# Moving the top-value subtraction and the weights' low halves between engines, with a new order on all four

## The chip, the cores and the metric

One core of a Trainium2 chip runs the kernel. The metric is the device time of one execution in microseconds (us); the kernel before took 276.75 us, the median of 3 runs (276.48 to 278.96).

## What is computed

One layer over 2048 tokens of width 256: a latent attention and a gated feed-forward network (FFN) whose weights come from a table of 16 values, each behind a layer norm, each normed again and added to the residual.

```python
x = layernorm(hidden); Q = x @ Wq.T + bq; V = x @ Wv.T + bv
logits = Q_head . latent_head / 4                 # 16 heads, 64 latents each
top, at = top_k(logits, 4)                        # only the 4 largest count
attn = softmax(top) @ latent[at] + V
x1 = hidden + layernorm(attn @ Wo.T + bo)
h = silu(n @ lut[gate_idx].T) * (n @ lut[up_idx].T)      # n = layernorm(x1), 688 inner values
out = x1 + layernorm(h @ lut[down_idx].T)
```

## The kernel before

**Tiles.** The tokens go in G = 8 groups of 256 (two halves t = 0, 1 of 128 tokens). Everything stays in SBUF, results of the matmuls in PSUM. The order of all work is written out by hand: each engine has a list of calls such as `top(3, 0, 2)`, helper functions issue the instructions, and semaphores tie the five lists together. An engine never overtakes its own list, so one call that waits holds all that stands behind it.

**Two halves of a number.** Products have to be as exact as float32, while TensorE's operands are rounded (type fp32r). So each operand is kept as a high half (the rounded value) and a low half (the rest), and `split3` makes three matmuls of each product. For a value in PSUM the high half is a copy by ScalarE (ACT). The low half is made in one of two ways:
- TensorE (PE) adds minus the high half to the same PSUM place (`take_off`, one matmul with a negative identity, 512 columns), and ACT copies what is left: `x_rest` with `xT_lo`, `q_rest` with `q_lo`, `attn_rest` with `attn_lo`.
- VectorE (DVE) subtracts the high half from PSUM directly (`low`, `biased_low`): `rT_lo`, and `ffn_weights_lo` for the FFN weights.

**FFN weights.** They are looked up in 9 pieces of up to 512 columns. Per piece, ACT turns the indices into bf16 (`convert`), DVE makes four one-hot tiles (`one_hot(i, s)`, tile `hot`), PE multiplies each with the table (`look_up(i, s)`, 12 matmuls) into one of the two banks GU0 and GU1, ACT copies the high half (`ffn_weights_hi`, tile `fhi`) and DVE makes the low half (`ffn_weights_lo`, tile `flo`). Only then may the piece after next use the bank. `centre_down` (DVE) takes the mean of the last pieces. The first `gate_up` waits for all nine. In the middle of these look-ups stands the attention of groups 0 to 2.

**Attention of a group.** norm (POOL) -> transpose (PE) -> halves -> `q` (PE) -> halves -> `logits` (PE, copied by ACT into `lg`, a row per head of 64 values and 4 large ones that fill it up to 68) -> `top` (DVE, MAX8 per head, four calls of four heads: `m8` holds the 4 large fillers and then the 4 largest) -> `mark` (DVE, MATCH_REPLACE per head writes a marker where a top value stands, tile `marked`), `shift_top` (DVE, L1159: the 4 top values minus the largest, tile `e4`), `shift` (POOL, L1700: all 64 minus the largest, tile `pr`) -> `top_exps`, `exps` (ACT) -> `sums`, `reciprocals` (DVE) -> `scale_exps` (POOL, L1707) -> `probs` (DVE, L1174: marker equal, times the scaled exponential) -> `turn_probs`, `weigh`, `attn_out` (PE) -> squares (ACT), `rstds` (POOL), `add_attn` (DVE).

**FFN of a group.** Six chunks f: `gate_up` (PE, 12 matmuls of 256 columns) -> `tanh` (ACT) -> `gate`, `hidden` (DVE, L1181, L1189) -> `h_hi` (ACT) -> `h_lo` (POOL, L1714) -> `down` (PE); then squares, `rstds`, `add_down` (DVE) and the store. From group 2 on the lists interleave the attention of group g + 3 or so with the FFN of group g.

Of the kernel before, what the change touches and what calls it, by code (L numbers as in the profile page):

```python
# [5 lines left out]
F32 = mybir.dt.float32  # L6
# [3 lines left out]
ALU = mybir.AluOpType  # L10
# [3 lines left out]
P = 128  # L14
T = 2048
D = 256
H = 16
HD = D // H
L = 64
# [35 lines left out]
def build(nc, x_d, wq_d, bq_d, wv_d, bv_d, wo_d, bo_d, lb_d, lw_d, lut_d, idx_d, out_d):  # L55
    ctx = ExitStack()
    with ctx:
# [67 lines left out]
        marked = [sb(f"marked{t}", [P, H, LROW]) for t in range(NT)]  # L125
# [49 lines left out]
        s_fhi = sem("ffn_weights_hi_made")  # L175
        s_flo = sem("ffn_weights_lo_made")
# [26 lines left out]
        s_pr = sem("probs")  # L203
# [89 lines left out]
        def _(pe):  # L293
# [65 lines left out]
            def turn_probs(g, t):  # L359
                pe.wait_ge(s_pr, NT * g + t + 1)  # L360
# [87 lines left out]

            pe.wait_ge(s_id, 2)
            turn_x(0)  # L450
            x_rest(0)
            look_up(0, 0)
            q(0)
            look_up(0, 1)
            q_rest(0)
            look_up(0, 2)
            look_up(0, 3)
            logits(0, 0)
            logits(0, 1)
            look_up(1, 0)  # L460
            turn_x(1)
            look_up(1, 1)
            look_up(1, 2)
            x_rest(1)
            look_up(1, 3)
            q(1)
            v(0)
# [4 lines left out]
            look_up(2, 0)  # L472
            look_up(2, 1)
            look_up(2, 2)
            turn_x(2)
            look_up(2, 3)
            look_up(3, 0)
            look_up(3, 1)
            look_up(3, 2)
            look_up(3, 3)  # L480
            turn_probs(0, 1)
            look_up(4, 0)
            look_up(4, 1)
            weigh(0)
            look_up(4, 2)
            look_up(4, 3)
            x_rest(2)
            attn_rest(0)
            look_up(5, 0)
            look_up(5, 1)  # L490
            q(2)
            look_up(5, 2)
            attn_out(0)
            q_rest(2)
            look_up(5, 3)
            look_up(6, 0)
            look_up(6, 1)
            logits(2, 0)
            logits(2, 1)
            look_up(6, 2)  # L500
            turn_probs(1, 0)
            look_up(6, 3)
            look_up(7, 0)
            turn_residual(0)
            look_up(7, 1)
            turn_x(3)
            v(1)
            look_up(7, 2)
            look_up(7, 3)
            turn_probs(1, 1)  # L510
            weigh(1)
            look_up(8, 0)
            look_up(8, 1)
            look_up(8, 2)
            x_rest(3)
            look_up(8, 3)
            attn_rest(1)
            q(3)
            attn_out(1)
            q_rest(3)  # L520
            gate_up(0, 0)
            gate_up(0, 1)
            logits(3, 0)
            gate_up(0, 2)
            logits(3, 1)
            down(0, 0)
            gate_up(0, 3)
            turn_probs(2, 0)
            turn_residual(1)
            down(0, 1)  # L530
            gate_up(0, 4)
            turn_x(4)
            v(2)
            gate_up(0, 5)
            down(0, 2)
            gate_up(1, 0)
            turn_probs(2, 1)
            down(0, 3)
            gate_up(1, 1)
            weigh(2)  # L540
            down(0, 4)
            gate_up(1, 2)
            attn_rest(2)
            x_rest(4)
            down(0, 5)
            gate_up(1, 3)
            q(4)
            attn_out(2)
            q_rest(4)
            down(1, 0)  # L550
            gate_up(1, 4)
            logits(4, 0)
            down(1, 1)
            logits(4, 1)
            turn_probs(3, 0)
            gate_up(1, 5)
            down(1, 2)
            down(1, 3)
            turn_residual(2)
            turn_probs(3, 1)  # L560
            turn_x(5)
            down(1, 4)
            v(3)
            gate_up(2, 0)
            weigh(3)
            down(1, 5)
            gate_up(2, 1)
            attn_rest(3)
            x_rest(5)
            gate_up(2, 2)  # L570
            attn_out(3)
            q(5)
            gate_up(2, 3)
            q_rest(5)
            gate_up(2, 4)
            logits(5, 0)
            down(2, 0)
            logits(5, 1)
            down(2, 1)
            turn_residual(3)  # L580
            turn_probs(4, 0)
            gate_up(2, 5)
            turn_probs(4, 1)
            turn_x(6)
            v(4)
            down(2, 2)
# [4 lines left out]
            x_rest(6)  # L591
            down(2, 4)
            gate_up(3, 1)
            q(6)
            attn_out(4)
            q_rest(6)
            down(2, 5)
            gate_up(3, 2)
            logits(6, 0)
            gate_up(3, 3)  # L600
            turn_probs(5, 0)
            logits(6, 1)
            down(3, 0)
            turn_x(7)
            down(3, 1)
            turn_residual(4)
            turn_probs(5, 1)
            down(3, 2)
            gate_up(3, 4)
            v(5)  # L610
            down(3, 3)
            weigh(5)
            gate_up(3, 5)
            down(3, 4)
            x_rest(7)
            attn_rest(5)
            gate_up(4, 0)
            q(7)
            attn_out(5)
            q_rest(7)  # L620
            down(3, 5)
            gate_up(4, 1)
            logits(7, 0)
            gate_up(4, 2)
            logits(7, 1)
            turn_probs(6, 0)
            turn_residual(5)
            turn_probs(6, 1)
            down(4, 0)
            gate_up(4, 3)  # L630
            v(6)
            down(4, 1)
            weigh(6)
            down(4, 2)
            gate_up(4, 4)
            attn_rest(6)
            down(4, 3)
            turn_probs(7, 0)
            attn_out(6)
            gate_up(4, 5)  # L640
            gate_up(5, 0)
            gate_up(5, 1)
            down(4, 4)
            gate_up(5, 2)
            turn_probs(7, 1)
            down(4, 5)
            turn_residual(6)
            gate_up(5, 3)
            gate_up(5, 4)
            v(7)  # L650
            down(5, 0)
            weigh(7)
            down(5, 1)
            gate_up(5, 5)
            attn_rest(7)
            down(5, 2)
            gate_up(6, 0)
            down(5, 3)
# [5 lines left out]
            gate_up(6, 3)  # L664
            gate_up(6, 4)
            turn_residual(7)
            down(6, 0)
            gate_up(6, 5)
            down(6, 1)
            gate_up(7, 0)  # L670
            down(6, 2)
            gate_up(7, 1)
            down(6, 3)
            gate_up(7, 2)
            down(6, 4)
            gate_up(7, 3)
            down(6, 5)
            gate_up(7, 4)
            gate_up(7, 5)
            down(7, 0)  # L680
# [7 lines left out]
        def _(act):  # L688
            def first_part(dst, src, done):
                return act.activation(dst, src, ACT.Copy).then_inc(done, 1)  # L690

# [33 lines left out]
            def top_exps(g, t):  # L725
                act.wait_ge(s_e4, NT * g + t + 1)
                act.activation(w4[t][:, :, :], e4[t][:, :, :], ACT.Exp, scale=HD ** -0.5).then_inc(s_w4, 1)
# [99 lines left out]
            xT_hi(0)  # L827
            xT_lo(0)
            convert(0)
            wq_hi()  # L830
            blocks_hi()
            q_hi(0)
            q_lo(0)
            ffn_weights_hi(0)
            convert(1)
            logits(0, 0)
            logits(0, 1)
            xT_hi(1)
            convert(2)
            ffn_weights_hi(1)  # L840
            xT_lo(1)
            wv_hi()
            top_exps(0, 0)
            exps(0, 0)
            q_hi(1)
            q_lo(1)
            logits(1, 0)
            convert(3)
            wo_hi()
            probs_turned(0, 0)  # L850
            convert(4)
            ffn_weights_hi(2)
            exps(0, 1)
            top_exps(0, 1)
            logits(1, 1)
            convert(5)
            ffn_weights_hi(3)
            probs_turned(0, 1)
            xT_hi(2)
            attn_hi(0)  # L860
            convert(6)
            ffn_weights_hi(4)
            exps(1, 0)
            xT_lo(2)
            top_exps(1, 0)
            attn_lo(0)
            q_hi(2)
            convert(7)
            squares_attn(0)
            q_lo(2)  # L870
            ffn_weights_hi(5)
            logits(2, 0)
            squares_residual(0)
            convert(8)
            probs_turned(1, 0)
            rT_hi(0)
            top_exps(1, 1)
            exps(1, 1)
            logits(2, 1)
            ffn_weights_hi(6)  # L880
            probs_turned(1, 1)
            ffn_weights_hi(7)
            xT_hi(3)
            attn_hi(1)
            xT_lo(3)
            attn_lo(1)
            ffn_weights_hi(8)
            q_hi(3)
            exps(2, 0)
            squares_attn(1)  # L890
            q_lo(3)
            top_exps(2, 0)
            tanh(0, 0)
            tanh(0, 1)
            h_hi(0, 0)
            logits(3, 0)
            squares_residual(1)
            tanh(0, 2)
            h_hi(0, 1)
            h_hi(0, 2)  # L900
            tanh(0, 3)
            top_exps(2, 1)
            probs_turned(2, 0)
            rT_hi(1)
            exps(2, 1)
            h_hi(0, 3)
            tanh(0, 4)
            logits(3, 1)
            h_hi(0, 4)
            tanh(0, 5)  # L910
            tanh(1, 0)
            h_hi(0, 5)
            probs_turned(2, 1)
            h_hi(1, 0)
            top_exps(3, 0)
            tanh(1, 1)
            exps(3, 0)
            xT_hi(4)
            attn_hi(2)
            h_hi(1, 1)  # L920
            tanh(1, 2)
            attn_lo(2)
            xT_lo(4)
            squares_down(0)
            h_hi(1, 2)
            tanh(1, 3)
            q_hi(4)
            h_hi(1, 3)
            squares_attn(2)
            q_lo(4)  # L930
# [993 lines left out]
```

## Time and profile before

| | |
|---|---|
| median of 3 runs | 276.75 us (276.48 to 278.96) |
| the profiled execution | 278.7 us |
| its span in the trace | 276.9 us |
| busy: PE, DVE, ACT, POOL | 228.5, 224.5, 167.7, 154.4 us |
| mean granted TensorE clock | 0.951 of full speed |

The span is what the trace covers, from the first to the last instruction; 1.8 us of the execution lie outside it. Busy times are sums over recorded instructions. Records of instructions that follow one another on DVE overlap by some 0.08 us, those of matmuls by more than half, so for the room that an instruction takes on its engine one compares the starts of two neighbours.

### The profile page before, as it was taken

How to read it: one execution, taken by the hardware profiler on the slowest of the kernel's cores; microseconds unless marked ns; L12 is line 12 of the kernel's file. 1: busy time of each engine (PE TensorE's matmuls, PEld its weight loads, DVE VectorE, ACT ScalarE, POOL GpSimd, SP SyncE). 2: the span in 40 equal slices, each digit the busy share in tenths (PEclk: the TensorE clock that was granted, in tenths of full speed). 3: DMA queues.
4: the chain of work that ended last, by engine and by line, in shares of the span. 5: the costliest groups of instructions: out<-in, count | busy, mean ns of one | idle time of the engine just before them, and what ended most of it. 6: DMA issues, size and time to landing. Idle time of an engine off the chain costs nothing.

```text
span 276.9 us, 6188 instructions
## 1 busy us (share of the span) xinstructions
PE 228.5 (83%) x2088; PEld 189.6 (68%) x2088; DVE 224.5 (81%) x1094; ACT 167.7 (61%) x373; POOL 154.4 (56%) x181
## 2 busy tenths in 40 slices
PE   0397663487987799998979999989899999999982
PEld 0163531033643499988878988979798898898981
DVE  4347999999998989989999999889979995336341
ACT  1539663547764576757677876684678385545441
POOL 6130543413547038977786797486677669238351
PEclk9999977559999799999999999999999999999997
DMA  7999998602000000000100000010001000101011
GB/s 167 237 211 274 247 220 185 153 22 57 0 4 2 0 2 2 2 0 0 41 1 2 25 14 2 4 38 2 2 0 40 0 5 0 40 0 38 4 38 38
DMA packets 8100, 14.69 MB, mean 53 GB/s; under 512 B 1283, under 2 KB 7045, under 8 KB 7045
## 3 DMA queue, kind: packets, MB, share of 16 engines
q1 hardware_dynamic: 8068, 14.30, 21.8%
q8 instruction: 16, 0.26, 0.4%
q14 instruction: 16, 0.12, 0.2%
HBM read 12.20 MB, written 2.10 MB: 52 GB/s over the span
## 4 chain that ended last, share of the span: by engine, by line
DVE 34%; PE 30%; POOL 16%; ACT 10%; issue 8%; DMA 1%; POOLq 0%; DVEq 0%; ACTq 0%
DVE marked L1153 10%; DVE m L1144 5%; DVE hot L1197 5%; PE GU L444 4%; POOL pr L1707 4%; DVE e L1159 3%; PE GU L297 3%; PE GU L299 3%; PE GU L298 3%; POOL rn L1682 2%; PE Y L297 2%; POOL hlo L1714 2%; ACT rep L789 2%; PE X L384 2%; ACT squares_r L750 2%
## 5 line engine op out<-in xcount | busy, mean ns | idle before, releaser
L1153 DVE MATCH_REPLACE8 marked<-m,lg 128x68 f32<-128x68 f32 x256 | 51.5, 210 | 0.0
L297 PE MATMUL GU<-rThi,fhi 128*128 128x256 f32 x176 | 50.5, 287 | 1.0 <-DVE gates L1189 1.0
L298 PE MATMUL GU<-rTlo,fhi 128*128 128x256 f32 x176 | 49.5, 281 | 0.0
L299 PE MATMUL GU<-rThi,flo 128*128 128x256 f32 x176 | 49.4, 281 | 0.0
L1714 POOL TENSOR_TENSOR hlo<-gates,hhi 128x256 fp32r<-128x256 f32 (+1 forms) x48 | 36.7, 768 | 22.4 <-ACT hhi L690 22.3
L1700 POOL TENSOR_TENSOR pr<-lg,m 128x1024 f32<-128x1024 f32 x16 | 31.4, 1963 | 28.7 <-DVE m L1144 27.4
L444 PE MATMUL GU<-hot,pick 128*32 128x512 bf16 (+1 forms) x432 | 33.2, 443 | 16.9 <-DVE hot L1197 16.9
L1707 POOL TENSOR_TENSOR pr<-pr,r 128x1024 f32<-128x1024 f32 x16 | 31.2, 1948 | 23.3 <-DVE r L1169 22.8
L1144 DVE MAX8 m<-lg 128x8 f32<-128x68 f32 x256 | 38.0, 214 | 0.4 <-ACT lg L718 0.4
L297 PEld LDWEIGHTS GU<-rThi,fhi 128*128 128x128 f32 x176 | 33.2, 188 | 2.3 <-DVE gates L1189 1.8
L444 PEld LDWEIGHTS GU<-hot,pick 128*32 128x32 bf16 x432 | 11.4, 109 | 33.6 <-DVE hot L1197 17.1
L298 PEld LDWEIGHTS GU<-rTlo,fhi 128*128 128x128 f32 x176 | 33.1, 188 | 0.2
L299 PEld LDWEIGHTS GU<-rThi,flo 128*128 128x128 f32 x176 | 33.2, 188 | 0.0
L1197 DVE TENSOR_SCALAR hot<-rep 128x2048 bf16<-128x2048 bf16 (+1 forms) x36 | 26.8, 750 | 5.3 <-ACT rep L789 5.3
L297 PE MATMUL Y<-fhi,hhi 128*128 128x256 f32 x96 | 29.2, 304 | 2.4 <-POOL hlo L1714 1.5
L690 ACT ACTIVATE hhi<-gates 128x256 fp32r<-128x256 f32 (+1 forms) x48 | 20.0, 417 | 17.0 <-DVE gates L1189 16.8
L1181 DVE SCALAR_TENSOR_TENSOR gates<-gates,GU 128x256 f32<-128x256 f32 (+1 forms) x48 | 19.7, 410 | 12.5 <-ACT gates L774 12.2
L774 ACT ACTIVATE gates<-GU 128x256 f32<-128x256 f32 (+1 forms) x48 | 18.3, 381 | 16.3 <-PE GU L299 16.0
L298 PE MATMUL Y<-flo,hhi 128*128 128x256 f32 x96 | 27.0, 282 | 0.0
L299 PE MATMUL Y<-fhi,hlo 128*128 128x256 f32 x96 | 27.0, 281 | 0.0
L1174 DVE SCALAR_TENSOR_TENSOR pr<-marked,pr 128x1024 f32<-128x1024 f32 x16 | 22.5, 1406 | 2.4 <-POOL pr L1707 2.1
L1189 DVE TENSOR_TENSOR gates<-gates,GU 128x256 f32<-128x256 f32 (+1 forms) x48 | 19.8, 412 | 4.4 <-POOL hlo L1714 3.7
(126 smaller groups left out, 621.8 us busy)
## 6 DMA issues: line engine op xcount, KB each, us to landing
idx<-idx_in SPq DMA_DIRECT2D x32, 256.0 KB, 10.6
out<-idx SPq DMA_DIRECT2D x8, 256.0 KB, 2.1
x<-x_in SPq DMA_DIRECT2D x1, 1024.0 KB, 17.8
x<-x_in SPq DMA_DIRECT2D x2, 256.0 KB, 5.1
x<-x_in SPq DMA_DIRECT2D x1, 512.0 KB, 14.1
idx<-idx_in SPq DMA_DIRECT2D x4, 128.0 KB, 3.0
pT<-wq_in SPq DMA_DIRECT2D x1, 256.0 KB, 6.5
pT<-lb_in SPq DMA_DIRECT2D x1, 256.0 KB, 6.9
```

What stands on the lines that cost most here:

```text
L297: pe.matmul(out, lh, rh, start=first, stop=False, skip_group_check=True)
L298: pe.matmul(out, lh, rl, start=False, stop=False, skip_group_check=True)
L299: return pe.matmul(out, ll, rh, start=False, stop=last, skip_group_check=True)
L444: last = pe.matmul(bank_of(i)[b * RB:(b + 1) * RB, 0:w], pick[:, s, p, :], hot[:, s, b, 0:w], start=s == 0 and p == 0, stop=s == STEPS - 1 ...
L690: return act.activation(dst, src, ACT.Copy).then_inc(done, 1)
L1144: last = dve.max(m8[t][:, h, :], lg[t][:, h, :])
L1153: last = dve.match_replace(marked[t][:, h, :], m8[t][:, h, :], lg[t][:, h, :], MARK)
L1174: dve.scalar_tensor_tensor(pr[t][:, :, :], marked[t][:, :, 0:L], MARK, pr[t][:, :, :], ALU.is_equal, ALU.mult).then_inc(s_pr, 1)
L1197: dve.tensor_scalar(hot[:, s, :, 0:w], rep[i % 2][:, :, 0:w], float(NB * s), None, ALU.is_equal)\
L1700: pool.tensor_tensor(pr[t][:, :, :], lg[t][:, :, 0:L], m8[t][:, :, K_TOP:K_TOP + 1].broadcast_to([P, H, L]), ALU.subtract)\
L1707: pool.tensor_tensor(pr[t][:, :, :], pr[t][:, :, :], r4[t][:, :].rearrange("p (h a) -> p h a", a=1).broadcast_to([P, H, L]), ALU.mult)\
L1714: pool.tensor_tensor(hlo[0:rows, f, :], h32[0:rows, f % 2, :], hhi[0:rows, f, :].bitcast(F32), ALU.subtract).then_inc(s_hlo, 1)
```

## The change

- **`shift_top` goes from DVE to POOL**, ahead of `shift` of the same tile.
- **The low halves of the FFN weights** go from DVE's subtraction to PE and ACT: `weights_rest(i)` is one `take_off` on the bank, `ffn_weights_lo(i)` a copy by ACT (two with a bias where the piece holds parts of the down matrix).
- **For groups 5, 6 and 7** the low halves of x, q and attention go the other way: `x_rest`, `q_rest` and `attn_rest` are no longer called, nor `xT_lo`, `q_lo`, `attn_lo` of ACT; DVE makes them.
- `mark` works on 64 columns, not 68, and `marked` is that wide. `probs` raises one semaphore per half t.
- **All four lists are in a new order.** SP's list is the same.

```diff
-            def ffn_weights_lo(i):                 # on DVE
-                dve.wait_ge(s_fhi, i + 1)
-                if cut:
-                    last = dve.tensor_tensor(flo[:, a:a + cut], bank_of(i)[:, 0:cut], fhi[:, a:a + cut].bitcast(F32),
-                                             ALU.subtract)
...
+            def weights_rest(i):                   # on PE
+                a, w = PIECES[i]
+                if i == 0:
+                    pe.wait_ge(s_neg, 1)
+                if i + 1 == NP:
+                    pe.wait_ge(s_pad, 1)
+                pe.wait_ge(s_fhi, i + 1)
+                take_off(bank_of(i)[:, 0:w], fhi[:, a:a + w], s_fng)
...
+            def ffn_weights_lo(i):                 # on ACT
+                act.wait_ge(s_fng, i + 1)
+                if cut:
+                    last = act.activation(flo[:, a:a + cut], bank_of(i)[:, 0:cut], ACT.Copy)
+                for f, lo in blocks:
+                    last = act.activation(flo[0:rows, a + lo:a + lo + D], bank_of(i)[0:rows, lo:lo + D], ACT.Identity,
+                                          bias=nm_d[0:rows, f:f + 1])
+                last.then_inc(s_flo, 1)
...
+            def xT_lo(g):                          # on DVE, groups 5 to 7
+                dve.wait_ge(s_xThi, g + 1)
+                low(xTlo[:, g % 2, :, :], XT, xThi[:, g % 2, :, :], s_xTlo)
+            def q_lo(g):
+                dve.wait_ge(s_qhi, g + 1)
+                for m in range(KC):
+                    last = biased_low(qlo[:, m, :], Q[:, m, :], bqv[:, 0, m:m + 1], qhi[:, m, :])
+                last.then_inc(s_qlo, 1)
...
-                    last = dve.match_replace(marked[t][:, h, :], m8[t][:, h, :], lg[t][:, h, :], MARK)
+                    last = dve.match_replace(marked[t][:, h, :], m8[t][:, h, :], lg[t][:, h, 0:L], MARK)
...
+            def shift_top(g, t):                   # on POOL, was on DVE
+                pool.wait_ge(s_top, NT * g + t + 1)
+                after(pool, s_w4, NT * (g - 1) + t + 1)
+                pool.tensor_tensor(e4[t][:, :, :], m8[t][:, :, K_TOP:2 * K_TOP],
+                                   m8[t][:, :, K_TOP:K_TOP + 1].broadcast_to([P, H, K_TOP]), ALU.subtract)\
+                    .then_inc(s_e4, 1)
...
 # one place of PE's list
-            look_up(5, 0)
-            look_up(5, 1)
+            weights_rest(2)
+            attn_out(0)
```

The order of DVE's list before, where the look-ups of pieces 4 and 5 stand (`hot` is a one-hot tile, `m8_0` and `marked0` belong to half 0 of group 1, `m8_1` to half 1):

```order
L1144 MAX m8_0<-lg0 128x8 x4
L1197 TENSOR_SCALAR hot<-rep1 128x2048
L1153 MATCH_REPLACE marked0<-m8_0,lg0 128x68 x4
L1159 TENSOR_TENSOR e4_0<-m8_0 128x64
L1153 MATCH_REPLACE marked0<-m8_0,lg0 128x68 x4
L1197 TENSOR_SCALAR hot<-rep1 128x2048
L1153 MATCH_REPLACE marked0<-m8_0,lg0 128x68 x4
L1217 TENSOR_TENSOR flo<-GU0,fhi 128x512
L1153 MATCH_REPLACE marked0<-m8_0,lg0 128x68 x4
```

And DVE's list after, at the end of group 1's `top` and the start of the dense look-ups (piece 2 on):

```order
L1209 SCALAR_TENSOR_TENSOR pr1<-marked1,pr1 128x1024
L1183 MAX m8_1<-lg1 128x8 x4
L1232 TENSOR_SCALAR hot<-rep0 128x2048
L1199 TENSOR_REDUCE s4_0<-w4_0 128x16
L1183 MAX m8_1<-lg1 128x8 x4
L1204 RECIPROCAL r4_0<-s4_0 128x16
L1183 MAX m8_1<-lg1 128x8 x4
L1232 TENSOR_SCALAR hot<-rep0 128x2048
L1183 MAX m8_1<-lg1 128x8 x4
L1232 TENSOR_SCALAR hot<-rep0 128x2048
```

The rows of `e4` and `flo` are gone from DVE, and all of group 0's attention and the `top` of group 1 stand ahead of the second one-hot tile of piece 2; before, that tile was made when only the first half of group 0 was through.

POOL's list before, where the attention of groups 1 and 2 meets the first FFN chunks (`pr0<-lg0,m8_0` is `shift`, `pr0<-pr0,r4_0` is `scale_exps`, `hlo` is `h_lo`):

```order
L1700 TENSOR_TENSOR pr0<-lg0,m8_0 128x1024
L1673 TENSOR_SCALAR ve_a<-ss_a 128x2
L1676 TENSOR_TENSOR rstd_a<-ve_a,half 128x2
L1707 TENSOR_TENSOR pr0<-pr0,r4_0 128x1024
L1714 TENSOR_TENSOR hlo<-gates,hhi 128x256
L1673 TENSOR_SCALAR ve_r<-ss_r 128x2
```

And after, at the same group:

```order
L1713 TENSOR_TENSOR e4_0<-m8_0 128x64
L1706 TENSOR_TENSOR pr0<-lg0,m8_0 128x1024
L1720 TENSOR_TENSOR pr0<-pr0,r4_0 128x1024
L1679 TENSOR_SCALAR ve_a<-ss_a 128x2
L1682 TENSOR_TENSOR rstd_a<-ve_a,half 128x2
L1713 TENSOR_TENSOR e4_1<-m8_1 128x64
L1706 TENSOR_TENSOR pr1<-lg1,m8_1 128x1024
L1679 TENSOR_SCALAR ve_r<-ss_r 128x2
```

Each `shift` has the small `e4` subtraction ahead of it, and the second `shift` of group 2 now stands ahead of the first `h_lo`.

## Rows read from the trace of the kernel before

**Rows 1.** The page: the chain that ended last, by engine.
```profile
DVE 34%; PE 30%; POOL 16%; ACT 10%; issue 8%; DMA 1%; POOLq 0%; DVEq 0%; ACTq 0%
```

**Rows 2.** Windows by stage: length, busy PE, PEld, DVE, ACT, POOL; clock, DMA, GB/s.
```profile
0.00:24.00 24.00, 11.07 (x98) 6.73 (x102) 10.83 (x39) 10.75 (x14) 7.59 (x23) 1.00 0.95 217
24.00:103.40 79.40, 57.54 (x624) 34.24 (x615) 76.32 (x357) 48.56 (x82) 30.64 (x25) 0.85 0.40 90
103.40:226.60 123.20, 116.72 (x1015) 107.28 (x1015) 116.26 (x652) 85.54 (x208) 91.64 (x96) 1.00 0.03 10
226.60:276.90 50.30, 43.17 (x361) 41.39 (x359) 21.12 (x50) 22.88 (x70) 24.48 (x38) 0.97 0.07 22
```

**Rows 3.** Waits between 24.00 and 103.40 us: who waited for whom.
```profile
POOL pr L1700 <- DVE m L1144: 25.1, 3, 9.2
```

**Rows 4.** Groups: shift_top and the weights' low halves; after the last bar the idle before.
```profile
L1159 DVE TENSOR_TENSOR e<-m 128x64 f32<-128x64 f32 x16 | 12.7, 797 | 0.0
L1217 DVE TENSOR_TENSOR flo<-GU,fhi 128x512 fp32r<-128x512 f32 (+1 forms) x6 | 3.8, 630 | 3.8 <-ACT fhi L799 3.8
L1096 DVE SCALAR_TENSOR_TENSOR flo<-GU,nm_d,fhi 128x256 fp32r<-128x256 f32 (+1 forms) x6 | 2.7, 476 | 0.2 <-ACT fhi L801 0.2
```

**Rows 5.** Windows of shift_top's tile e alone, up to and behind gate(0,0): DVE, ACT.
```profile
0.00:103.40 103.40, 4.49 (x5) 1.31 (x5) 0.88 0.53 119
103.40:226.60 123.20, 8.26 (x11) 2.83 (x11) 1.00 0.03 10
```

**Rows 6.** Timeline at three places: start us, us, engine, line, operation.
```profile
48.78 1.94 POOL L1700 TENSOR_TENSOR pr<-lg,m 128x1024 f32<-128x1024 f32 x1
49.15 1.65 DVE L1159 TENSOR_TENSOR e<-m 128x64 f32<-128x64 f32 x1
...
54.21 1.90 POOL L1707 TENSOR_TENSOR pr<-pr,r 128x1024 f32<-128x1024 f32 x1 [3.50 <-DVE r L1169]
54.53 2.13 DVE L1197 TENSOR_SCALAR hot<-rep 128x2048 bf16<-128x2048 bf16 x1
...
57.12 0.67 DVE L1197 TENSOR_SCALAR hot<-rep 128x2048 bf16<-128x2048 bf16 x1
...
82.05 0.21 DVE L1159 TENSOR_TENSOR e<-m 128x64 f32<-128x64 f32 x1
82.18 0.08 DVE L1153 MATCH_VALUE_LOAD marked<-m,lg 128x8 f32 x1
```

**Rows 7.** Chain that ended last, in order of time: start, us, what.
```profile
40.08 0.53 DVE m L1144 x4
...
52.19 0.80 DVE marked L1153 x4
...
76.59 0.92 PE LP L355 x12
...
137.17 0.88 DVE x L1119 x2
...
142.57 0.87 PE LP L364 x8
```

**Rows 8.** Groups by form: what the moved work costs on POOL, PE, ACT and DVE.
```profile
L1700 POOL TENSOR_TENSOR pr<-lg,m 128x1024 f32<-128x1024 f32 x16 | 31.4, 1963 | 28.7 <-DVE m L1144 27.4 <-PE LP L364 1.2
L1714 POOL TENSOR_TENSOR hlo<-gates,hhi 128x256 fp32r<-128x256 f32 x40 | 30.9, 776 | 15.4 <-ACT hhi L690 15.4
L1093 DVE TENSOR_TENSOR rTlo<-X,rThi 128x512 fp32r<-128x512 f32 x8 | 5.5, 685 | 1.9 <-ACT rThi L690 1.9
L690 ACT ACTIVATE xTlo<-LP 128x512 fp32r<-128x512 f32 x8 | 4.9, 607 | 3.3 <-PE LP L311 3.3
L311 PE MATMUL LP<-xThi,neg 128*128 128x512 f32 x8 | 3.9, 482 | 0.8 <-ACT xThi L690 0.8
```

**Rows 9.** Windows in the look-up stage, with the granted clock.
```profile
34.00:62.00 28.00, 16.16 (x148) 7.39 (x152) 27.70 (x111) 13.56 (x15) 10.00 (x9) 0.64 0.67 147
62.00:90.00 28.00, 22.63 (x285) 13.04 (x277) 26.70 (x117) 18.19 (x33) 14.05 (x12) 0.99 0.07 17
```

More of the change, by code:

```diff
@@ L202, in build @@
         s_sc = sem("exps_scaled")
-        s_pr = sem("probs")
+        s_pr = [sem(f"probs_{t}") for t in range(NT)]
         s_pT = sem("pT_in_psum")
@@ L856, in _ @@
-            convert(5)
-            ffn_weights_hi(3)
-            probs_turned(0, 1)
             xT_hi(2)
             attn_hi(0)
-            convert(6)
[L862 to L874, printed above, removed]
+            ffn_weights_hi(2)
@@ L875, in _ @@
+            top_exps(1, 1)
+            attn_lo(0)
+            ffn_weights_lo(2)
+            xT_lo(2)
+            exps(1, 1)
+            squares_attn(0)
+            q_hi(2)
+            convert(5)
+            squares_residual(0)
+            ffn_weights_hi(3)
+            q_lo(2)
+            ffn_weights_lo(3)
+            logits(2, 0)
+            convert(6)
             probs_turned(1, 0)
             rT_hi(0)
-            top_exps(1, 1)
-            exps(1, 1)
+            ffn_weights_hi(4)
@@ L1493, in _ @@
+            q_lo(5)
+            mark(4, 1, 3)
+            probs(4, 1)
             gate(2, 1)
-            mark(4, 1, 0)
+            add_attn(3)
+            top(5, 0, 0)
             hidden(2, 1)
-            gate(2, 2)
-            shift_top(4, 1)
-            hidden(2, 2)
-            mark(4, 1, 1)
-            sums(4, 1)
-            mark(4, 1, 2)
-            reciprocals(4, 1)
-            mark(4, 1, 3)
-            add_down(1)
-            add_attn(3)
-            gate(2, 3)
-            probs(4, 1)
@@ L1508, in _ @@
-            hidden(2, 3)
-            gate(2, 4)
-            hidden(2, 4)
-            top(5, 0, 0)
             top(5, 0, 1)
@@ L1557, in _ @@
             mark(6, 0, 2)
-            reciprocals(6, 0)
             mark(6, 0, 3)
-            top(6, 1, 0)
-            gate(3, 4)
-            top(6, 1, 1)
-            hidden(3, 4)
-            top(6, 1, 2)
+            xT_lo(7)
+            attn_lo(5)
+            gate(4, 0)
             probs(6, 0)
-            top(6, 1, 3)
+            hidden(4, 0)
             mark(6, 1, 0)
-            gate(3, 5)
-            shift_top(6, 1)
-            hidden(3, 5)
+            q_lo(7)
             mark(6, 1, 1)
-            sums(6, 1)
@@ L1599, in _ @@
-            hidden(4, 3)
-            top(7, 1, 1)
-            probs(7, 0)
-            top(7, 1, 2)
             top(7, 1, 3)
             gate(4, 4)
+            mark(7, 0, 0)
+            sums(7, 1)
+            hidden(4, 4)
+            reciprocals(7, 1)
+            mark(7, 0, 1)
+            mark(7, 0, 2)
+            attn_lo(6)
+            mark(7, 0, 3)
+            gate(4, 5)
+            probs(7, 0)
+            hidden(4, 5)
             mark(7, 1, 0)
-            hidden(4, 4)
-            shift_top(7, 1)
```

978 lines of the change are left out of this document (496 added, 482 removed).

## The prediction

> **What bounds the kernel now.** I read the chain that ended last first: 34% of it is DVE, 30% PE, 16% POOL [rows 1]. So no engine bounds the whole program; the question is which one bounds which stage. I therefore cut the span at two places that every engine passes in the same state of the work: where DVE begins gate(0,0), the first FFN chunk (103.4 us), and where it begins gate(5,0) (226.6 us). The windows between them [rows 2] tell it:
> - 0 to 24 us, start: nobody is busy half the time; loads, first norm, first look-ups.
> - 24 to 103.4 us, look-ups with the attention of groups 0 to 2 (stage A): DVE busy 76.3 of 79.4 us, 96%. PE 57.5, ACT 48.6, POOL 30.6. DVE sets the pace.
> - 103.4 to 226.6 us, attention beside FFN (stage B): PE 116.7 of 123.2 (95%), DVE 116.3 (94%). Two engines near their limit.
> - 226.6 to 276.9 us, the last three groups' FFN (tail): PE 43.2 of 50.3, DVE 21.1. PE and the latency of a chunk.
>
> The waits of stage A say the same from the other side: POOL's `shift` waits 25.1 us for DVE's MAX8, in three waits [rows 3]. So what leaves DVE in stage A shortens the program nearly one to one, what leaves it in stage B only as far as PE can follow, and in the tail DVE has room.
>
> **What shift_top really costs.** Its 16 instructions take 12.7 us on DVE, 797 ns each, for 64 elements [rows 4]. The timeline shows why: at 48.78 us POOL starts `shift` for 1.94 us, to 50.72; at 49.15 DVE starts shift_top, for 1.65 us, to 50.80. At 82.05 it meets no such POOL instruction and takes 0.21, of which 0.08 overlap with the next (82.05 to 82.18 between the starts) [rows 6]. DVE thus stands still until POOL is through. The same happens to a one-hot tile: 2.13 us against 0.67, beside POOL's 1.90 us that began at 54.21 [rows 6]. The Trainium skill has this as a rule: in "SBUF — State Buffer", section "SBUF: two separate sides", VectorE and GpSimd share a port pair as an exclusive lock, for VectorE instructions with two SBUF inputs or in a two-port mode. By that rule, the trace agrees (shift_top ends with POOL's instruction to 0.1 us), the stalls need not vanish with shift_top; this is rival 3.
>
> **Stage A, on DVE.** Times between starts, that is a duration less 0.08 us of overlap.
> - shift_top: the five of stage A take 4.49 us [rows 5], less 5 x 0.08: 4.1 us gone.
> - Low halves of the weights: 3.8 + 2.7 us in 12 instructions [rows 4], less 12 x 0.08: 5.5 us gone.
> - Narrower `mark`: 64 of 68 columns, and a MATCH_REPLACE with its load takes 0.80/4 = 0.20 us [rows 7]; at most 4/68 of that, 12 ns, on 256 of them: 3 us, at least nothing. I take 1 us in all, 0.3 of it here.
> - Moved in ahead of gate(0,0) by the new order: two calls `top` (8 MAX8, 2 x 0.53), add_attn(1) 0.88 [rows 7], one reciprocal (some 0.15): 2.1 us more.
>
> Sum on DVE: -4.1 - 5.5 - 0.3 + 2.1 = -7.8 us. Around it three smaller terms. DVE sat idle 3.8 us in one wait for the first piece's high half [rows 4]; that wait was ahead of flo(0) and leaves with it, while the next one-hot tile waits for ACT's second `convert`, which now stands two calls earlier. I take 2 us of it: -2. Against it, the new order puts one-hot tiles or `probs` right beside POOL's `shift` in at least three places of stage A (behind the `top` of group 1's two halves and of group 2's first), and each such meeting costs up to 2.13 - 0.67 = 1.5 us [rows 6]; before, some stood so too. I take +2. And a bank is now free one step later: take_off 0.48 and ACT's copy 0.61 against DVE's 0.63 to 0.69 [rows 4, 8], some 0.4 us and two hand-overs, on 9 pieces with two banks in turn. PE and ACT carry 9 x 0.48 = 4.3 and about 9 x 0.6 = 5.5 us more, on 57.5 and 48.6 of 79.4 us [rows 2]: both still have room. I take +0.8. Stage A and the start: -7.8 - 2 + 2 + 0.8 = **-7.0 us**.
>
> **Stage B.** DVE: the other 11 shift_top 8.26 us [rows 5] less 0.9 = -7.4; the 2.1 us that went ahead of gate(0,0); two `mark` calls (1.6) and one add_attn (0.9) that now stand behind gate(5,0): -2.5; narrower marks -0.7. New: three xT_lo at 0.60 (a duration of 0.685 like rTlo's [rows 8], less 0.08), three q_lo and two attn_lo of two instructions of 0.476 [rows 4], 0.78 us each: +5.7. Sum -7.0 us. PE: it loses eight take_offs, 8 x 0.48 = 3.8 us at most and half of that by the room they take, two `logits` (0.92 each, now in stage A) and one turn_probs (0.87, now in the tail) [rows 7]: -4.6 to -6.5 us. Since PE and DVE are equally loaded, the stage can shorten by no more than the smaller of the two. ACT, 85.5 of 123.2 us, loses eight calls of 0.6 to 0.9 and is no hindrance. I take **-4.5 us**.
>
> POOL gets 16 times the shift_top. From 776 ns for 256 elements and 1963 for 1024 [rows 8] a straight line gives 0.48 us for 64; the bounds are 0.21 (DVE undisturbed) and 0.78 (four times the elements): 3.4 to 12.5 us in all, 7.7 by the line. The Trainium skill speaks against such a move: "GPSIMD Engine Reference", section "4.1 Engine selection", wants elementwise work on VectorE, as GpSimd takes about twice as long with two inputs; by it an instruction would be 0.42 us, within my bounds. POOL is busy 91.6 of 123.2 us in stage B. Behind the waiting shift_top stand `shift` and then `h_lo`, for which PE's `down` and DVE's `hidden` wait; but `shift` waited for the same `top` before, so only its 0.48 us is added, while `top_exps` can start without DVE's stall. I set this even.
>
> **Tail.** DVE gets 3.3 us more on 21.1 of 50.3, PE loses one take_off and gains one turn_probs: 0.
>
> **Sum.** -7.0 - 4.5 = -11.5 us. The profiled execution took 278.7 us, 1.8 of them outside its span; it would become 267.2. It lies 1.95 us above the median of the runs, so a median of 276.75 becomes **265.3 us**. Own range 262 to 269: the narrower marks between 0 and -3 us, the new meetings with POOL 0 to +4.5, the start 0 to -3.8. Chance 0.50.
>
> **Rivals.**
> 1. *PE holds stage B.* PE is at 95%, and what it loses came from places where it waited. Then only stage A's 7.0 count: 269.8 us. Against it: DVE at 94% must be the releaser in much of that stage. 0.15.
> 2. *More than the sum.* The lists are planned anew around the lighter DVE, and the idle time of both stages shrinks: PE has 6.5 us in stage B and 7.1 in the tail [rows 2]. With half of that: -11.5 - 6.8 = -18.3, 258.5 us. 0.17.
> 3. *The stalls only move.* 12.75 us less 16 x 0.21 = 9.4 us of shift_top's time was waiting for POOL. If one-hot tiles, `probs` and the like take these stalls over, 9.4 come back: 276.75 - 2.1 = 274.7 us. Against it: after `top` there often stands `mark`, which runs beside POOL's `shift` undisturbed (0.80 for four). 0.12.
> 4. *Slower: PE's clock.* In 34 to 62 us PE is busy 16.2 of 28 us and is granted 0.64 of full speed, so mostly the lower level, 1.2 GHz; in 62 to 90, busy 22.6, it has 0.99 [rows 9]. The new order makes DVE do all of group 0 and the `top` of group 1, some 25 us, with only one one-hot tile in between, so PE gets idler first, and then comes a dense stretch of look-ups with 27 tiles. PE has some 40 of stage A's 57.5 us [rows 2] still before it there. If it did all that at 1.2 GHz it would need 80 us where DVE needs some 40. The point of decision: once more than 11.5 us of PE's work are done at half speed beyond what happens now, and nothing hides it, the gain is gone; with half of it at the low level 20 us are added, 276.75 - 11.5 + 20 = 285.3 us. Against it: once the look-ups are dense PE is busy, and then it got its clock back before. 0.06.
>
> **The numbers.** A measurement of this kernel tells about 1% (2.8 us) from no change, so faster means below 274.0 and slower above 279.5. The forecast, rivals 1 and 2 are faster, 0.82, and of rival 3 a sixth: 0.84. Same: the rest of rival 3: 0.10. Slower: rival 4: 0.06. For the range I take rival 2 in at 258 and most of rival 3 at 275.
>
> **What would show it right or wrong.** In the changed kernel's profile: DVE busy 212 us, not 224.5; no DVE row for e; POOL rows for it at about 0.5 us; gate(0,0) at 96 and gate(5,0) at 215 us, with some 50 us behind it. If gate(0,0) is still beyond 100, stage A has a new bound: look at PE's granted clock between 30 and 60 us and at the longest one-hot tiles. If stage B still takes 123 us, PE holds it. The forecast is wrong if the time is above 270 or below 261.

## The result, and the profile after

The changed kernel takes 260.27 us, the median of 4 runs (259.64 to 260.66); the kernel before took 277.86 us over 4 runs, the three shown above and one beside them. The ratio is 0.9366, with a 95% interval of 0.9303 to 0.9429: 6.3% faster. (Three of the twenty executions of e9 and e10 below ran in a slower state; the ratios leave them out.) The profiled execution took 259.64 us with a span of 257.9, against 278.7 and 276.9: 19 us between the two executions that the profiles show, 17.6 between the medians. The forecast was 265.3 us, inside a range of 258 to 275; it took 11.5 us off a median of 276.75, and 17.6 came off.

The same three cuts as in [rows 2], now at 96.0 and 208.6 us, where gate(0,0) and gate(5,0) start (busy PE, PEld, DVE, ACT, POOL; then clock, DMA, GB/s):

```profile
0.00:24.00 24.00, 9.83 (x90) 5.11 (x90) 11.16 (x40) 9.79 (x13) 7.99 (x23) 1.00 0.95 229
24.00:96.00 72.00, 59.69 (x667) 37.86 (x660) 67.83 (x350) 55.73 (x100) 37.74 (x33) 0.93 0.41 95
96.00:208.60 112.60, 110.53 (x977) 103.11 (x976) 110.26 (x625) 78.58 (x189) 89.05 (x104) 1.00 0.03 11
208.60:257.90 49.30, 43.41 (x368) 42.11 (x366) 24.27 (x69) 23.24 (x69) 22.49 (x39) 0.99 0.07 22
```

| | before | after | difference | forecast |
|---|---|---|---|---|
| start and stage A (look-ups) | 103.4 | 96.0 | -7.4 | -7.0 |
| stage B (attention beside FFN) | 123.2 | 112.6 | -10.6 | -4.5 |
| tail | 50.3 | 49.3 | -1.0 | 0 |

Stage A came out near its forecast. Stage B gave more than twice its term. In it PE is now busy for 110.5 of 112.6 us, where [rows 2] had 116.7 of 123.2: 6.2 us of work went and 4.4 us of idle time too. On DVE it is 6.0 us of work and 4.6 of idle (116.3 of 123.2 against 110.3 of 112.6). Both engines are at 98%.

The page's engines, and its chain that ended last (against 34% DVE and 30% PE in [rows 1]):

```profile
PE 223.5 (87%) x2088; PEld 188.2 (73%) x2088; DVE 213.5 (83%) x1081; ACT 167.3 (65%) x370; POOL 157.3 (61%) x197
...
PE 61%; DVE 18%; ACT 8%; issue 5%; POOL 4%; DMA 2%; SPq 1%; POOLq 0%; DVEq 0%; ACTq 0%
```

Most of the chain is now PE's. And the groups that answer to [rows 4] and [rows 8]:

```profile
L1193 DVE MATCH_REPLACE8 marked<-m,lg 128x64 f32<-128x64 f32 x256 | 50.4, 207 | 0.0
L1706 POOL TENSOR_TENSOR pr<-lg,m 128x1024 f32<-128x1024 f32 x16 | 31.0, 1940 | 0.0
L1232 DVE TENSOR_SCALAR hot<-rep 128x2048 bf16<-128x2048 bf16 (+1 forms) x36 | 26.0, 730 | 9.9 <-ACT rep L812 9.9
L1713 POOL TENSOR_TENSOR e<-m 128x64 f32<-128x64 f32 x16 | 6.3, 396 | 24.1 <-DVE m L1183 24.0
```

shift_top costs POOL 396 ns in the mean, 6.3 us in all, where the line gave 480 and 7.7. Half of the 16 take 294 ns or less, and one takes 1193 (least, median, longest in the view of the tile):

```profile
L1713 POOL TENSOR_TENSOR e<-m x16: 284/294/1193, 27.0 to 199.8; 128x64 f32<-128x64 f32 x16
```

The longest started 0.16 us behind a `probs` of DVE that took 1.20 us. `mark` got 1.1 us cheaper in all (51.5 to 50.4); the forecast took 1. The long wait for MAX8, on `shift` in [rows 3], has moved to the instruction that now stands ahead of it.

### The profile page after: what moved, and what is told of

It reads as the page before. It is cut to its first block, busy times and chain, and to the rows that moved or that the text cites. A ratio compares the mean times of both kernels' runs of the same rounds, so it can differ in the third digit from the quotient of the medians.

```text
span 257.9 us, 6246 instructions
## 1 busy us (share of the span) xinstructions
PE 223.5 (87%) x2088; PEld 188.2 (73%) x2088; DVE 213.5 (83%) x1081; ACT 167.3 (65%) x370; POOL 157.3 (61%) x197
## 3 DMA queue, kind: packets, MB, share of 16 engines
q1 hardware_dynamic: 8068, 14.30, 22.5%
## 4 chain that ended last, share of the span: by engine, by line
PE 61%; DVE 18%; ACT 8%; issue 5%; POOL 4%; DMA 2%; SPq 1%; POOLq 0%; DVEq 0%; ACTq 0%
PE GU L298 7%; PE GU L300 6%; PE GU L299 6%; PE GU L445 5%; DVE m L1183 5%; PE Y L298 4%; DVE marked L1193 4%; PE LP L356 4%; PE Y L299 3%; PE Y L300 3%; PE LP L365 3%; PE X L298 3%; PE X L300 3%; PE X L299 3%; DMA idx<-idx_in 2%
## 5 line engine op out<-in xcount | busy, mean ns | idle before, releaser
L1193 DVE MATCH_REPLACE8 marked<-m,lg 128x64 f32<-128x64 f32 x256 | 50.4, 207 | 0.0
L1720 POOL TENSOR_TENSOR pr<-pr,r 128x1024 f32<-128x1024 f32 x16 | 32.6, 2039 | 9.5 <-ACT pr L745 7.3
L1232 DVE TENSOR_SCALAR hot<-rep 128x2048 bf16<-128x2048 bf16 (+1 forms) x36 | 26.0, 730 | 9.9 <-ACT rep L812 9.9
L445 PE MATMUL GU<-hot,pick 128*32 128x512 bf16 (+1 forms) x432 | 28.5, 390 | 3.4 <-DVE hot L1232 3.3
L797 ACT ACTIVATE gates<-GU 128x256 f32<-128x256 f32 (+1 forms) x48 | 18.2, 381 | 17.6 <-PE GU L300 17.3
L1209 DVE SCALAR_TENSOR_TENSOR pr<-marked,pr 128x1024 f32<-128x1024 f32 x16 | 23.6, 1474 | 0.3
L445 PEld LDWEIGHTS GU<-hot,pick 128*32 128x32 bf16 x432 | 9.8, 98 | 15.5 <-issue 8.0
L1713 POOL TENSOR_TENSOR e<-m 128x64 f32<-128x64 f32 x16 | 6.3, 396 | 24.1 <-DVE m L1183 24.0
```

Of the source, the lines that this page charges most:

```text
L445: last = pe.matmul(bank_of(i)[b * RB:(b + 1) * RB, 0:w], pick[:, s, p, :], hot[:, s, b, 0:w], start=s == 0 and p == 0, stop=s == STEPS - 1 ...
L1193: last = dve.match_replace(marked[t][:, h, :], m8[t][:, h, :], lg[t][:, h, 0:L], MARK)
L1209: dve.scalar_tensor_tensor(pr[t][:, :, :], marked[t][:, :, :], MARK, pr[t][:, :, :], ALU.is_equal, ALU.mult).then_inc(s_pr[t], 1)
L1232: dve.tensor_scalar(hot[:, s, :, 0:w], rep[i % 2][:, :, 0:w], float(NB * s), None, ALU.is_equal)\
L1720: pool.tensor_tensor(pr[t][:, :, :], pr[t][:, :, :], r4[t][:, :].rearrange("p (h a) -> p h a", a=1).broadcast_to([P, H, L]), ALU.mult)\
```

## The experiments

Four questions: is it POOL's lock that made shift_top dear; what is each move worth by itself; does it need the new order; and where do stage B's extra 6 us come from. All times are medians, and each ratio stands against runs of the kernel before on the same chip (their medians lay between 276.9 and 278.7 us). Where gate(0,0) starts, how long stage B takes and how long the tail behind it are read from the one profiled execution of each run, cut as above. "Lock theory" in what follows is the reading of [rows 6]: DVE stands still because POOL's `shift` has begun.

| run | time us | ratio to before (95%) | gate(0,0) | stage B | tail |
|---|---|---|---|---|---|
| before | 277.86 | | 103.4 | 123.2 | 50.3 |
| changed | 260.27 | 0.937 (0.930 to 0.943) | 96.0 | 112.5 | 49.3 |
| e1 shift_top directly behind top | 273.29 | 0.982 (0.978 to 0.985) | 102.0 | 119.2 | 50.4 |
| e2 shift_top on POOL, old order | 272.34 | 0.979 (0.974 to 0.985) | 100.1 | 119.4 | 50.3 |
| e3 e2 + weights' move and narrower `mark`, old order | 283.25 | 1.019 (1.014 to 1.023) | 111.9 | 119.2 | 50.3 |
| e4 new order until the FFN | 268.21 | 0.965 (0.960 to 0.970) | 96.1 | 119.4 | 50.3 |
| e5 changed, late lows back | 272.57 | 0.982 (0.977 to 0.986) | 96.8 | 123.4 | 50.6 |
| e6 changed, shift_top on DVE at once | 270.91 | 0.977 (0.972 to 0.982) | 106.9 | 112.8 | 49.3 |
| e7 the same, one call later | 269.67 | 0.973 (0.967 to 0.979) | 100.1 | 116.7 | 49.2 |
| e8 changed, weights' lows on DVE | 264.11 | 0.952 (0.947 to 0.957) | 100.0 | 112.5 | 49.3 |
| e9 e2 + late lows on DVE | 280.15 | 1.006 (1.002 to 1.009) | 99.6 | 126.6 | 49.9 |
| e10 e4 + late lows on DVE | 276.39 | 0.994 (0.990 to 0.997) | 96.0 | 126.7 | 50.0 |
| e11 changed, group 4's lows too | 261.22 | 0.938 (0.932 to 0.943) | 97.1 | 113.3 | 49.3 |
| e12 e5 with room for PE and ACT | 266.60 | 0.958 (0.955 to 0.962) | 96.1 | 117.3 | 51.4 |

**e1, shift_top on DVE, directly behind the last MAX8.** It moves up by one to five calls in DVE's list of the kernel before; the first of the 16 places:

```diff
             top(0, 0, 3)
+            shift_top(0, 0)
             mark(0, 0, 0)
-            shift_top(0, 0)
```

> The kernel before, with one edit: shift_top stays on DVE but stands directly behind the last MAX8 of its tile, not one mark call later. Lock theory (DVE stood still because POOL's shift had begun): DVE now issues it before POOL has seen the semaphore, so its 16 rows fall from 0.80 us to some 0.2 to 0.3 each, DVE loses 8 to 9 us of busy time, and the time falls by 5 to 8 us, to 270 to 273. Rival (the operation itself is slow on DVE, or the stall only passes to a neighbour): rows stay near 0.8 or others grow by the same amount, and the time stays within 2 us of before.

273.3 us, 0.3 beyond the slow edge of what the lock theory gave. Its row, beside [rows 4]'s 797 ns:

```profile
L1159 DVE TENSOR_TENSOR e<-m 128x64 f32<-128x64 f32 x16 | 4.7, 292 | 0.5
```

The same instruction on the same engine costs 292 ns instead of 797, by its place alone. That settles what made it dear: what POOL was doing when it started, not the operation. 8 us left DVE's rows of it, some 5 us came out at the end; the one-hot rows rose from 750 to 809 ns (x36, 2.1 us), so a part of the stall did pass on.

**e2, shift_top on POOL in the old order.** The changed kernel's function, with a call ahead of each `shift`:

```diff
+            shift_top(0, 0)                        # on POOL
             shift(0, 0)
```

> The kernel before in its old order, only shift_top moved to POOL, ahead of shift. If the moves carry the gain: DVE loses 12 us busy, POOL gains 6, and the time falls by 6 to 9 us, to 269 to 272. If the new order carries it: the freed time is lost again in waits, and the time falls by 3 us at most.

272.3 us, some 6 us less: this move works without a new order, at the low end of the first branch. gate(0,0) moves by 3.3 us and stage B by 3.8. The one-hot rows rose here too, from 750 to 786 ns (x36, 1.3 us). In stage B it matters little which engine makes the subtraction, as e1 and e2 take 119.2 and 119.4 us; in stage A POOL is better by 1.9 us.

**e3, all moves but the late ones, old order.** e2 with the narrower `mark` and nine calls each on PE and ACT, two of them:

```diff
+            weights_rest(0)                        # PE, one call behind look_up(0, 3)
...
+            ffn_weights_lo(0)                      # ACT, one call behind ffn_weights_hi(0)
```

> The kernel before in its old order, with shift_top on POOL, the narrower mark and the weights' low halves on PE and ACT (each take_off and copy put in one call behind the last look-up and the high half); low halves of the late groups as before. By the sum of the prediction (moves count): gate(0,0) at 96 to 98 us and a time of 266 to 269. If the order is needed to turn the moves into time: 271 to 275, with gate(0,0) beyond 99.

Neither: 283.3 us, slower than before. Stage B is that of e2, all of the loss lies ahead of gate(0,0), 11.8 us behind e2's. The waits of PE from 30 to 108 us:

```profile
PE GU L445 <- DVE hot L1232: 8.0, 6, 2.5
PE GU L312 <- ACT fhi L833: 4.7, 3, 2.4
...
PE GU L312 <- ACT fhi L831: 2.2, 1, 2.2
```

L312 is the take_off. It waits 6.9 us for the high half by ACT, and the look-ups and transposes behind it wait along. The same move that frees DVE stops PE, where the lists leave no room for it. For pieces 6 and 7 the call stands further on in PE's list. The take_off's waits are not the whole loss. From 24 us to gate(0,0), e2 and then e3 (columns as above):

```profile
24.00:100.10 76.10, 55.90 (x628) 33.44 (x629) 74.09 (x352) 48.98 (x83) 31.73 (x30) 0.89 0.41 91
24.00:111.90 87.90, 64.20 (x622) 38.85 (x623) 68.29 (x341) 53.05 (x93) 30.69 (x30) 0.83 0.35 80
```

PE is also busy 8.3 us longer there, for nine take_offs (0.48 us each in [rows 8]) on top of the same work, and its granted clock is 0.83 against 0.89. How much of the 11.8 us is this clock and how much the waits stays open, and only this one placement of the calls was run.

**e4, the new order up to the first FFN chunk, the old one behind.**

```diff
             gate_up(0, 2)                          # PE's list
+            down(0, 0)                             # old order; what already ran is left out
+            gate_up(0, 3)
             turn_probs(2, 0)
             turn_residual(1)
-            down(0, 0)
```

> The changed kernel up to the first FFN chunk, behind it the calls in the old order (shift_top on POOL ahead of shift), and the late groups' low halves on PE and ACT as before. gate(0,0) at 96 us as in the changed kernel. From there to gate(5,0) it took 123.2 us before and 112.6 after. If the new order closed the gaps of this stage: 116 to 120 us, a time of 265 to 269. If the moves did it, with the late low halves worth little: 113 to 114.5 us, a time of 261 to 263.

268.2 us, gate(0,0) at 96.1 and stage B 119.4: as the first branch had it (the new order closes stage B's gaps). So stage A is complete in this kernel, and 7 us of stage B's gain are not in shift_top, the weights or the narrower mark, but in stage B's new order together with the late low halves.

**e5, the late low halves back on PE and ACT in the changed kernel.** Nine calls each, with every copy of ACT one call behind its high half:

```diff
+            x_rest(5)                              # PE
             q(5)
...
-            xT_lo(5)                               # DVE
```

> The changed kernel with the low halves of groups 5, 6 and 7 (x, q, attention) back on PE and ACT; nothing else moved. Stage B was 123.2 us before, 119.3 with the moved shift_top in the old order, 112.5 in the changed kernel. If the new order closed the last 7 us: stage B stays at 112 to 114 and the time at 260 to 263 (ratio 0.937 to 0.946). If the shorter chain of the late groups did it: stage B 116 to 119, time 264 to 268 (0.950 to 0.963).

272.6 us, stage B 123.4, worse than either branch. DVE's gates wait 13.0 us for ACT's tanh in stage B:

```profile
DVE gates L1234 <- ACT gates L806: 13.0, 8, 3.7
...
ACT qlo L725 <- PE LP L312: 7.3, 3, 3.4
```

ACT stands at `q_lo` for PE's take_off, 7.3 us, and tanh is queued behind it. This measures my placement as much as the move; e12 mends that.

**e6 and e7, shift_top back on DVE in the changed kernel**, directly behind the last MAX8, or one call later:

```diff
             top(0, 0, 3)
+            shift_top(0, 0)                        # e6
             one_hot(2, 0)
+            shift_top(0, 0)                        # e7
```

> The changed kernel with shift_top back on DVE, directly behind the last MAX8 of its tile. Lock theory: it slips in before POOL's shift, 0.2 to 0.3 us each, so DVE pays some 2 to 3 us more and POOL 6 less; the time lies within 2 us of the changed kernel's 260.3, possibly below it (259 to 262). Rival (any work back on DVE costs its full old price): +12 us busy on DVE, 266 to 270.

> As the run before, but shift_top stands one call later on DVE, when POOL's shift has begun, as in the kernel before. Lock theory: its rows are 0.8 us and more, DVE busy 8 to 12 us above the changed kernel's 213.5, time 265 to 270. Rival (place on DVE doesn't matter): same as the run with shift_top directly behind.

In stage B both came as the lock theory has it: e6 equals the changed kernel (112.8), e7 with the stalls is 3.9 us longer (116.7), as before and e1 are 4.0 apart. e7's time lies inside the lock theory's range; its gate(0,0) is 4.0 us later than in the changed kernel. e6's 270.9 us lies outside both of its branches: in stage A it is the worse one, which neither theory had, with gate(0,0) at 106.9 and DVE busy for 220.4 us, 6.9 more than in the changed kernel instead of 2 to 3. The timeline of e6 and then of the changed kernel, at the same place of DVE's list:

```profile
25.90 2.19 DVE L1183 MAX8 m<-lg 128x8 f32<-128x68 f32 x16 [0.40 <-ACT lg L740]
28.12 0.23 DVE L1199 TENSOR_TENSOR e<-m 128x64 f32<-128x64 f32 x1
28.18 1.97 POOL L1728 TENSOR_TENSOR pr<-lg,m 128x1024 f32<-128x1024 f32 x1 [9.28 <-DVE m L1183]
28.27 2.43 DVE L1238 TENSOR_SCALAR hot<-rep 128x2048 bf16<-128x2048 bf16 x1
```

```profile
24.70 2.19 DVE L1183 MAX8 m<-lg 128x8 f32<-128x68 f32 x16 [0.40 <-ACT lg L740]
26.80 0.68 DVE L1232 TENSOR_SCALAR hot<-rep 128x2048 bf16<-128x2048 bf16 x1
26.97 0.66 POOL L1713 TENSOR_TENSOR e<-m 128x64 f32<-128x64 f32 x1 [8.39 <-DVE m L1183]
27.59 1.93 POOL L1706 TENSOR_TENSOR pr<-lg,m 128x1024 f32<-128x1024 f32 x1
```

In the changed kernel the one-hot tile starts at once behind the last MAX8, and POOL's small instruction has to wait for it (0.66 us instead of 0.29). In e6 the small instruction goes first, POOL's `shift` slips in behind it, and the one-hot tile takes 2.43 us. The stall has moved to a dearer place: this is rival 3 at work. Over the kernel e6's 36 one-hot tiles take 852 ns each against 730. Beside that, PE's clock is granted at 0.66 to 0.68 of full speed in three windows on end (columns as above):

```profile
34.00:44.00 10.00, 8.10 (x50) 7.08 (x50) 9.83 (x63) 8.45 (x13) 5.53 (x3) 0.68 1.03 219
44.00:54.00 10.00, 4.85 (x28) 3.44 (x32) 9.96 (x59) 3.83 (x6) 7.35 (x7) 0.66 0.27 61
54.00:64.00 10.00, 6.54 (x51) 2.38 (x43) 9.90 (x33) 4.87 (x9) 5.24 (x3) 0.67 0.20 48
```

The changed kernel has 0.97, 0.66 and 1.00 there, and is further on in its work by then. How much of the 10.8 us is clock and how much the stalls and what waits for them is not taken apart; 1.2 us were lost before the first shift_top (MAX8 at 25.90 against 24.70).

**e8, the weights' low halves back on DVE in the changed kernel.**

```diff
             one_hot(3, 2)
+            ffn_weights_lo(2)                      # DVE; no weights_rest, no copy on ACT
```

> The changed kernel with the low halves of the weights back on DVE (one subtraction per piece behind the next piece's third one-hot tile), PE and ACT without them. If DVE sets the pace of the look-ups: +5.5 us on DVE ahead of gate(0,0), which moves from 96 to 100 or 101, and a time of 264 to 266. If a bank's way over PE and ACT costs as much as it frees: gate(0,0) at 95 to 97, time 259 to 262.

264.1 us, gate(0,0) at 100.0, stage B unchanged: the first branch. So the move is worth 4.0 us in the new order, and cost 11.8 in the old one as placed in e3. gate(0,0) also equals e2's 100.1, although two calls `top` and one add_attn more stand ahead of it (some 2 us of DVE's time): up to there the new order by itself gave no more than that, and it made the weights' move possible.

**e9 and e10, the late low halves on DVE in the old order of stage B**, added to e2 and to e4:

```diff
+            xT_lo(5)                               # DVE
             gate(2, 1)
...
+            q_lo(5)
             gate(2, 3)
```

> The second experiment (old order, shift_top on POOL; 272.3 us, stage B 119.4) with the low halves of groups 5 to 7 moved to DVE, each just ahead of the gate whose tanh stands next behind the high half on ACT. If the late low halves themselves close the last 7 us of stage B: 112 to 115 us, time 265 to 268. If the new order is what closes them: stage B 118 to 121, time 271 to 274. In between if both are needed.

> The fourth experiment (new order up to the first FFN chunk, old order behind; 268.2 us, stage B 119.4) with the low halves of groups 5 to 7 on DVE. What is left between it and the changed kernel (stage B 112.5, 260.3 us) is the order of stage B alone. Order decides: 266 to 269, stage B 118 to 120. Low halves decide: 260 to 263, stage B 112 to 115.

Both outside both branches: stage B is 126.6 and 126.7 us, 7.2 and 7.3 longer than without the move, and e9 is 0.6% slower than before over its ten runs (the profiled one, 278.0 us, is the fastest of them). PE's logits in e9's stage B:

```profile
PE LP L355 <- DVE qlo L1079: 7.2, 3, 3.3
```

Three waits, one per late group, 7.2 us together, as much as the loss. `q_lo` stands deep in DVE's queue, PE's `logits` close behind `q`. Again the move without an order that fits it loses, in the one placement that was run.

**e11, group 4's low halves on DVE too.**

```diff
-            x_rest(4)                              # PE; likewise q_rest, attn_rest
...
+            xT_lo(4)                               # DVE, ahead of gate(1, 1)
```

> The changed kernel with group 4's low halves on DVE as well: PE loses three take_offs (0.7 to 1.4 us), ACT 2.3 us, DVE gets 2.2 us more where it is 98% busy. If PE and DVE hold stage B together, no gain: 259.5 to 262.5, stage B 112 to 114. If the shorter chain through the low halves is worth more than DVE's time: 256 to 259.

261.2 us, 0.938 (0.932 to 0.943), against the changed kernel's 0.937: no gain, as the first branch had it. None of the versions tried beats the changed kernel.

**e12, the late low halves on PE and ACT with room for them.**

```diff
             attn_rest(3)
+            x_rest(5)
             down(1, 5)
-            q(5)
             attn_out(3)
+            q(5)
             gate_up(2, 1)
+            q_rest(5)
```

> The changed kernel with the late groups' low halves back on PE and ACT as in the fifth experiment (272.6 us, stage B 123.4), but with the room that the old lists gave them: x_rest, q_rest and attn_rest have a down or a gate_up between high half and use, q and attn_out trade places, and ACT's copies stand two or three calls behind the high halves. If that experiment's loss was only my placement (the order decides, not where the low halves are made): stage B 112.5 to 115, time 260 to 263.5. If the shorter way over DVE is itself worth time in this order: stage B 117 to 121, time 265 to 270.

266.6 us over 6 runs, stage B 117.3, tail 51.4: the second branch, near its lower end. 6 us of e5's 12.3 were my placement. Stage B is 2.1 us shorter than in e4 by the new order alone, and 4.8 us shorter still with the late low halves on DVE. But the tail of e12 is 1.1 us longer than e4's and 2.1 longer than the changed kernel's: the last of the low halves on PE and ACT stand in it, and 2.3 us of DVE's work that e4 does in stage B. Over stage B and tail together the order gives 1.0 us and the low halves 6.9 (169.7, 168.7 and 161.9 us in e4, e12 and the changed kernel); between the medians it is 1.6 and 6.3. DVE's waits for ACT's tanh in stage B, in e12 and then in the changed kernel:

```profile
DVE gates L1234 <- ACT gates L806: 7.8, 8, 2.7
...
DVE gates L1216 <- ACT gates L797: 1.1, 3, 0.5
```

So e12 still has waits like those of e5, and better places may exist than those I found. Read this way, which is argued and not measured, the low halves' share is rather an upper bound for the move and the order's share a lower one.

## Why the prediction came out as it did

**What bounds the kernel, and the cuts: right.** DVE set the pace of stage A; in e2, e8 and the changed kernel gate(0,0) follows DVE's load there, and DVE is busy for 97% of the time from 24 us on in e2 and e8.

**shift_top and the lock: right, shown.** e1 changes nothing but the place and the row falls from 797 to 292 ns. In stage B the stall was worth 3.9 to 4.0 us, both in the old order (before against e1) and in the new one (e7 against e6). In e1 4.7 us of DVE's time in stage B went for it (8.26 to 3.55 us on the tile e).

**Stage A, -7.0: measured -7.4, and nearly by its terms.** shift_top was put at 4.1 us on DVE and brought 3.3 (e2), where 1.3 us of stall passed on to the one-hot tiles of the whole kernel; the weights at 5.5 us less 0.8 for the longer way and brought 4.0 (e8). The start brought nothing that I can name: the 2 us that I took for a `convert` standing earlier are not in the profile, where ACT stands for the DMA of the indices until 9.38 us, and DVE waits 9.9 us for ACT at the one-hot tiles, where before it waited 5.3 there and 3.8 at flo [rows 4]. The new meetings with POOL, +2, balanced it: one-hot tiles take 730 ns in the mean against 750 before, so they did not come on these, while `probs` rose by 1.1 us in all (22.5 to 23.6). Two wrong terms of opposite sign, so that the sum came out so near is in part luck.

**Stage B, -4.5: the step that failed; measured -10.6.** I worked out what leaves each engine well enough: DVE -7.0 forecast and 6.0 less busy, PE -4.6 to -6.5 forecast and 6.2 less busy. What failed is the sentence that the stage "can shorten by no more than the smaller of the two": it holds the idle time of both engines fixed. PE's idle fell from 6.5 to 2.1 us, DVE's from 6.9 to 2.3. By the runs: 3.8 to 4.0 us from shift_top (e2, e1), some 2 from the order (e12 against e4) and up to 4.8 from the late low halves within it (e12 against the changed kernel). I had booked the late low halves as a cost to DVE of 5.7 us and a relief to PE. What the traces of e12 and the changed kernel show beside that is that DVE's waits for tanh shrink from 7.8 to 1.1 us, while PE is 2.7 us less busy in stage B (113.2 to 110.5). That the low halves made on DVE save a hand-over to PE and one back on the path of the last groups, and that this is what closes the gaps, is my reading; no run separates it from ACT's shorter list.

**Rival 2, "more than the sum", came nearer than the forecast.** It took half of PE's idle time in stage B and in the tail, 6.8 us. The idle time of stage B gave 4.4, the tail got 1.0 shorter. As a saving it gave 18.3 us, the forecast 11.5, and 17.6 were measured. The result, 260.3, lies between it (258.5) and the forecast (265.3), 1.7 us outside the forecast's own range and just below the 261 that I had named as a mark for being wrong. The forecast stood on a median of 276.75 us for the kernel before; on 277.86, with the fourth run, it would have been 266.4. So the miss is 6.1 us rather than 5.0, and the saving was 1.5 times the forecast.

**Rival 1, "PE holds stage B", fell** for this order, though PE is now the engine of the chain. **Rival 3, "the stalls only move", is nearly false for the changed kernel and true in stage A of e6.** In the changed kernel `probs` rose by 1.1 us in all, and on POOL `scale_exps` from 31.2 to 32.6, against the 9.4 that the rival would have had come back. That `mark` is not stalled by `shift` holds (two MATCH_REPLACE that start at 48.82 and 49.02 us, beside the one of 48.78, take 0.21 us each), though the row that I read it from, at 52.19, has no `shift` beside it. The Trainium skill's rule in "SBUF — State Buffer", section "SBUF: two separate sides", that whichever of the two starts first gets the shared port pair for the whole instruction, agrees with these two timelines: the one-hot tile that started 0.09 us behind `shift` took 2.43 us, and POOL's subtraction that started 0.17 us behind the one-hot tile took 0.66. It is the starting order of two neighbours that decides who pays. **Rival 4, the clock, did not come:** 0.93 in stage A against 0.85. But e6 (0.66 to 0.68 in three windows) and e3 (0.83) show that it was a real danger.

**That "the moves" have a price of their own: wrong, and I had not seen it.** I priced them engine by engine. In the old order two of the three lose as placed here: the weights' move 11.8 us up to gate(0,0) instead of winning 4.0, the late low halves 7.2 in stage B instead of winning up to 4.8. Both leave behind, where there is no room, a hand-over for which an in-order engine stops with all that is queued behind it. A better placement in the old order was not looked for, so "needs the new order" is shown for these placements only.

## What to carry to other kernels

Where several engines run hand-written lists, price a moved step twice: by the time that it takes or frees, and by the first instruction that waits for it and what is queued behind that; the second term turned a move into a loss in e3 and e9. When one engine's load falls and the lists are planned anew, don't keep the idle time of the other engines fixed in the sum. And a VectorE instruction of the kinds that were stalled here, the small f32 subtraction or the bf16 one-hot tile, should start before GpSimd (POOL) does or stand where GpSimd is idle; which instruction stands directly behind the one that releases GpSimd decides who is stalled (e1, e6).

## What the runs showed of the hardware that I had not expected

- The stall works both ways, in starting order: POOL's 64-element subtraction takes 0.29 us in the median and 0.66 when a one-hot tile started 0.17 us ahead of it. The line through POOL's longer instructions (0.48) was too high for it.
- A one-hot tile of 0.68 us took 2.43 us when `shift` had started 0.09 us ahead of it.
- `mark` on 64 columns instead of 68 saves 3 ns of 210 for each head, 1 to 2%, where the columns are 6% fewer.
